# Where the mixing stage hands over to the routed tiles: six moved pieces of a fused two-layer kernel

## The chip, the cores and the metric

The kernel runs on one core of a Trainium2 chip. Every time is device time in microseconds of that core, for one execution. The engines are named as in the profile: PE is TensorE (PEld its weight loads), DVE is VectorE, ACT is ScalarE, POOL is GpSimd, SP is SyncE, whose queue issues most transfers (SPq). Each engine runs its own list of instructions in the written order, and semaphores tie the lists together.

## What is computed

32 sequences of 256 tokens with 128 channels (8192 tokens) go through two layers. In the reference, cut to its core:

```python
x = x + attn(layernorm(x))                      # 16 heads
h = layernorm(x)
x = x + h + 0.3 * (mlp_sel(h) @ Wo + bo)       # one expert per sequence, chosen by its last token
prev = scan over time: state' = x_t + state * d # "RWKV" mixing
v_in, r_in = mixes of x and prev
x = x + sigmoid(r_in @ Wr.T) * ((v_in @ Wv.T) @ Wo.T)
logits = ln(x) @ router_w.T + router_b; top 2 of 8 experts per token
x = x + sum over the two: gate_e * (gelu(ln_e(x) @ w1_e.T + b1_e) @ w2_e.T + b2_e)
```

The last line is the routed part: each of the 16384 (token, expert) pairs is computed once, in tiles of 256 rows that belong to one expert.

## The kernel before

The tokens are cut into 16 groups of 512 (GROUPS, `g`). After attention comes the mixing stage, a software pipeline: in step `k` (0 to 18) each engine works at several groups at once. Of the order on DVE in step `k` (lines 1623 to 1647) these matter here: `ffn_residual(k-2)`, `places(k-6)` (rows for the routed pairs), `norm_stats(1, k-2)`, `rwkv_residual(k-4)` with its statistics, `rsqrts(k)` (a chain of small "root" instructions, each waiting for the last), `scan(k-3)` (L1435), then `best_two(k-5)` (the top two, L1472 to L1491). `scan(g)` needs the transposed input YT of the same group, which ACT copies out of PSUM in the same step (`turned`, L1211); PE's `values_gates(g)` (L1796, L1797) needs the scan, and in its middle it issues `ranks(g-2)` (L1818, L1819), which needs the mask that `best_two(g-2)` writes (L1485). ACT's TH (L1229), DVE's MM (L1448) and X (L1452) follow `values_gates`.

Then come 71 routed tiles. In slot `s` PE runs `expert_turn(s)` (L1902, two transposes of loaded rows into one PSUM bank), `expert_first(s-1)` (L1910, eight matmul records with ACT's Gelu, L1303, behind) and `expert_second(s-2)` (L1920, sixteen). DVE runs `expert_turned(s)` (L1661, the copy out of the bank, before which PE cannot turn the next tile), `targets(s-2)` (L1668) and `results_out(s-2)` (L1675, L1679). The last two groups' routing is spread over slots 0 to 5. SP loads rows and weights of tile `j` into a ring of five places (L1067, L1068): tile `j` may be loaded when `results_out(j-5)` is done. POOL scatters normed tokens to `sorted_rows` in DRAM (L1165) and finished rows to `results` (L1173).

Which expert and rows a tile has is planned twice. The first 16 tiles (EARLY) come from the groups done so far. For the rest, `rows_of_rest` on DVE in slot 5 (L1569 to L1580, semaphore `planned`) is spread by PE with `spread_plan` in slot 6 (L1853), `find_tiles` on DVE works on it in slot 6 (L1588 to L1595), PE turns the lists in slot 7 (`turn_lists`, L1858) and DVE writes them in slot 7 (`list_tiles`, L1601). The end of each expert's rows must hold pads: eight transfers of `empty`, 130 KB each (L1105). SP issues them in one block after tile 15's load, first reading all eight row numbers (L1102), and waits for all of them, for the lists and for every scatter before it loads tile 16 (L1106 to L1108). At the end the results come back in nine parts, each as two transfers (k = 0 and 1, L1080), which DVE adds to X (L1685, L1687).

Of the kernel before, what the change touches and what calls it, by code (L numbers as in the profile page):

```python
# [13 lines left out]
P = 128  # L14
# [36 lines left out]
TOP = 2  # L51
# [793 lines left out]
def mixers_and_experts(nc, chip, X, ident, sorted_rows, tile_expert, tile_row, tables, routed, ring, t, out):  # L845
# [35 lines left out]
    with ExitStack() as ctx:  # L881
# [141 lines left out]
        def _(sp):  # L1023
# [47 lines left out]
                for i in range(OUTS):  # L1071
                    sp.wait_ge(returned[i], SUB * 16 * ((tiles - 1 - i) // OUTS + 1))

            def load_results(c):
                first, n, needs = PARTS_BACK[c]
                all_returned(needs)
                if c >= len(Y):
                    sp.wait_ge(added, c - len(Y) + 1)
                for k in range(TOP):
                    sp.dma_start(Y[c % len(Y)][:, k, 0:n * C], results.rearrange("(k p t) c -> p k (t c)", k=TOP, p=P)[  # L1080
                        :, k, first * C:(first + n) * C]).then_inc(y_in[c % len(Y)], 16)

# [14 lines left out]
            for j in range(EARLY):  # L1097
                load(j)


            sp.wait_ge(planned, ROWS_B)
            firsts = [sp.value_load(headi[0:1, e:e + 1], min_val=0, max_val=ER * CAP - E_SLOTS) for e in range(ER)]  # L1102
            sp.wait_ge(pad_set, 2)
            for row in firsts:
                sp.dma_start(sorted_rows[bass.ds(row, E_SLOTS), :].rearrange("(n p) c -> p n c", p=P), empty[:, :, :])\  # L1105
                    .then_inc(pads_in, 16)  # L1106
            sp.wait_ge(listed, 4)
            sp.wait_ge(pads_in, 16 * ER)  # L1108
            all_scattered(sp, GROUPS - 1)
# [8 lines left out]
            for c in (5, 6):  # L1118
                store(c)
            for c in (7, 8):  # L1120
                load_results(c)
            for c in (7, 8):
                store(c)
            sp.wait_ge(x_out, 16 * len(PARTS_BACK))
# [62 lines left out]
        def _(act):  # L1187
# [119 lines left out]
            for s in range(SLOTS):  # L1307
                if tile(s - FIRST):
                    expert_gelus(s - FIRST)
                if s == 0:  # L1310
                    turned(g - 1, zt_full, PO, ZT, zt_out, lg_full, 1)
                    copy(g - 1)
                    shares(g - 2)
                    act.wait_ge(scales, GROUPS + 4)
                    act.wait_ge(scattered[g % ZBUFS], scattered_by(g - ZBUFS))
                    apply(2, g + 4, ZX[:, g % ZBUFS, 0, :, 0:C], zn)
                if s == 2:
                    turned(g, zt_full, PO, ZT, zt_out, lg_full, 1)
                    copy(g)
                    shares(g - 1)  # L1320
                if s == 4:
                    shares(g)

        @block.vector
        def _(dve):
# [297 lines left out]
            for k in range(STEPS):  # L1623
                if valid(k):
                    norm_stats(0, k)
                if valid(k - 2):
                    ffn_residual(k - 2)
                if valid(k - 6):
                    places(k - 6)
                if valid(k - 2):  # L1630
                    norm_stats(1, k - 2)
                if valid(k - 4):
                    rwkv_residual(k - 4)
                    norm_stats(2, k - 4)
                if k == PLAN_A + 8:
                    list_tiles(0, EARLY, PT0, SEGS_A, 1)
                if norms(k):
                    rsqrts(k)
                if valid(k - 3):
                    scan(k - 3)  # L1640
                if valid(k - 5):
                    best_two(k - 5)
                if k * FOLD < ER:
                    for e in range(k * FOLD, min(ER, (k + 1) * FOLD)):
                        fold(e)
                if k == PLAN_A + 6:
                    rows_of_first()
                if k == PLAN_A + 7:
                    find_tiles(0, EARLY, PT0, SEGS_A, VA)
# [1 line left out]
            g = GROUPS - 1  # L1651
            places(g - 2)
            rwkv_residual(g)
            norm_stats(2, g)
            rsqrts(g + 4)

            def expert_turned(j):
                dve.wait_ge(t2_full, j + 1)
# [30 lines left out]
            for s in range(SLOTS):  # L1689
                if tile(s):  # L1690
                    expert_turned(s)
                if s == 1:
                    best_two(g - 1)
                if s == 2:
                    places(g - 1)
                if s == 3:
                    best_two(g)
                if s == 4:
                    places(g)
                if tile(s - SECOND):  # L1700
                    targets(s - SECOND)
                    results_out(s - SECOND)
                if s == 5:
                    rows_of_rest()
                if s == 6:
                    find_tiles(1, NT - EARLY, PO, SEGS, VB)
                if s == 7:
                    list_tiles(1, NT - EARLY, PO, SEGS, 3)
                if s in ADD_AT:
                    add_results(ADD_AT.index(s))  # L1710
# [4 lines left out]
        def _(pe):  # L1715
# [209 lines left out]
            for s in range(SLOTS):  # L1925
# [9 lines left out]
                    pe.wait_ge(yt_out, GROUPS)  # L1935
                if s == 3:
                    router(g)
                if s == 6:
                    pe.wait_ge(zt_out, GROUPS)
                    spread_plan(1, NT - EARLY, PO, VB, VB.shape[1])  # L1940
                if tile(s - FIRST):
# [3 lines left out]
                    route_turn(g)  # L1945
                if s == 4:
                    ranks(g)
                if s == 7:
                    turn_lists(1, NT - EARLY, PO)
                if s == EARLY + SECOND:  # L1950
                    pe.wait_ge(listed, 4)
                if tile(s - SECOND):
                    expert_second(s - SECOND)


def network(nc, t, out):
# [49 lines left out]
```

## Time and profile before

| | |
|---|---|
| median of three runs | 1084.76 us (1082.04 to 1085.47) |
| profiled execution | 1084.04 us, its span 1082.3 us |
| PE busy | 940.1 us, 87% |
| DVE busy | 726.9 us, 67% |
| ACT busy | 656.5 us, 61% |
| POOL busy | 518.1 us, 48% |

The span runs from the first to the last instruction; some 1.7 us lie around it. The busy share is over the whole span, and the engines' shares differ much from stage to stage: attention takes until about 467 us, mixing until about 765 us, and the routed tiles the rest. The granted clock is given as a share of 2.4 GHz, with only 2.4 and 1.2 GHz granted, so a mean of 0.66 is a mixture of both.

### The profile page before, as it was taken

The page shows a single profiled execution, that of the slowest core. Times are in us where ns is not written, and L with a number is a line of the kernel's source. Part 1 is how long each engine was busy: PE and PEld are TensorE (multiplying, and loading weights), DVE is VectorE, ACT ScalarE, POOL GpSimd, SP SyncE. Part 2 cuts the span into 40 slices and gives each one's busy share as a digit, 9 for nine tenths or more (in the row PEclk, how much of TensorE's full clock was granted, in tenths as well). Part 3 has the DMA queues.
Part 4 walks back from the last instruction along what each step waited for, and adds up shares of the span by engine and source line. Part 5 has one row for each costly group of instructions (what it writes and reads, how often), then busy time and mean ns, then how long its engine had stood idle before and what let it go on. Part 6 is the DMA issues. An engine that isn't in the chain of part 4 may idle for free.

```text
span 1082.3 us, 24777 instructions
## 1 busy us (share of the span) xinstructions
PE 940.1 (87%) x7911; PEld 667.1 (62%) x7911; DVE 726.9 (67%) x2128; ACT 656.5 (61%) x1433; POOL 518.1 (48%) x808
## 2 busy tenths in 40 slices
PE   2799999999999999827999999984789699999992
PEld 0244444444544454326877777773679599999992
DVE  6788889889899989114278888988643133343444
ACT  2178888888888888713378877783434244444440
POOL 5666566666655550000002555554577255555552
PEclk9789999999999999966599989997799899999997
DMA  7322222222222220063012222211345444466865
GB/s 199 89 61 62 63 62 63 64 68 76 73 64 78 68 71 3 2 189 120 20 42 75 72 68 86 67 60 43 129 134 164 140 150 149 164 202 207 279 205 190
DMA packets 90795, 111.50 MB, mean 103 GB/s; under 512 B 13524, under 2 KB 67914, under 8 KB 90608
## 3 DMA queue, kind: packets, MB, share of 16 engines
q1 hardware_dynamic: 81600, 92.61, 28.2%
q0 software_dynamic: 8640, 16.93, 4.8%
q8 instruction: 68, 1.11, 0.4%
q10 hardware_dynamic: 432, 0.39, 0.2%
q14 instruction: 55, 0.45, 0.1%
HBM read 29.65 MB, written 23.09 MB: 49 GB/s over the span
## 4 chain that ended last, share of the span: by engine, by line
PE 33%; DVE 16%; issue 3%; DMA 2%; SPq 2%; ACT 1%; POOL 0%; DVEq 0%; POOLq 0%; ACTq 0%
PE mix_bpt L1920 11%; PE mix_bph L1910 6%; PE mix_bpvg L1910 5%; DVE mix_stat L1380 2%; PE mix_bpt L1902 1%; DVE mix_ST L1435 1%; PE mix_bpo L1777 1%; PE mix_bpm L1847 1%; PE mix_bpvg L1796 1%; PE mix_bph L1764 1%; PE mix_bpo L1779 1%; PE mix_bpvg L1797 1%; DVE X L1452 1%; DVE mix_MM L1448 1%; SPq L1028 1%
## 5 line engine op out<-in xcount | busy, mean ns | idle before, releaser
L590 DVE TENSOR_REDUCE attn_NM<-attn_smax 128x2 f32<-128x512 f32 x512 | 325.6, 683 | 43.9 <-PE attn_smax L720 41.6
L515 ACT ACTIVATE attn_PR<-attn_score 128x512 f32<-128x512 f32 x512 | 278.1, 598 | 58.8 <-PE attn_score L736 56.5
L1165 POOL DMA_INDIRECT sorted_rows<-mix_ZX,mix_SI x128 | 127.0, 992 | 205.5 <-issue 154.1
L1173 POOL DMA_INDIRECT results<-mix_YS,mix_IT x142 | 141.3, 995 | 128.4 <-DVE mix_IT L1668 84.9
L720 PE MATMUL attn_smax<-attn_KP,attn_QP 64*128 64x256 bf16 x1024 | 170.8, 279 | 15.1 <-DMA attn_KP<-attn_edge 12.5
L736 PE MATMUL attn_score<-attn_QP,attn_KP 64*128 64x256 bf16 x1024 | 165.3, 273 | 11.5 <-DVE attn_NM L590 8.8
L1303 ACT ACTIVATE mix_W<-mix_bph,attn_L 128x256 f32<-128x256 f32 x142 | 60.4, 474 | 160.7 <-PE mix_bph L1910 160.7
L736 PEld LDWEIGHTS attn_score<-attn_QP,attn_KP 64*128 64x128 bf16 x1024 | 70.8, 94 | 114.4 <-ACT attn_PR L515 82.4
L1920 PEld LDWEIGHTS mix_bpt<-attn_W2T,mix_W 128*128 128x128 f32 x1136 | 137.7, 192 | 5.2 <-issue 1.7
L1920 PE MATMUL mix_bpt<-attn_W2T,mix_W 128*128 x1136 | 138.6, 275 | 1.3 <-DVE mix_YB L1675 0.7
L768 PE MATMUL attn_pv<-attn_PR,attn_V 128*32 128x256 f32 x2048 | 136.8, 385 | 2.6 <-ACT attn_PVS L523 2.0
L1675 DVE TENSOR_TENSOR mix_YB<-mix_bpt,attn_L 128x256 f32<-128x256 f32 x71 | 30.1, 424 | 158.9 <-PE mix_bpt L1920 156.3
L720 PEld LDWEIGHTS attn_smax<-attn_KP,attn_QP 64*128 64x128 bf16 x1024 | 70.0, 95 | 30.5 <-issue 14.4
L768 PEld LDWEIGHTS attn_pv<-attn_PR,attn_V 128*32 128x32 f32 x2048 | 54.0, 109 | 51.6 <-issue 23.7
L1910 PE MATMUL mix_bph<-mix_GXT,attn_L 128*128 128x256 f32 x284 | 76.1, 392 | 0.0
L1910 PE MATMUL mix_bpvg<-mix_GXT,attn_L 128*128 128x256 f32 x284 | 75.0, 388 | 0.0
L1303 ACT ACTIVATE mix_W<-mix_bpvg,attn_L 128x256 f32<-128x256 f32 x142 | 64.5, 474 | 1.7 <-PE mix_bpvg L1910 1.7
L1796 PE MATMUL mix_bpvg<-mix_WM,mix_YT 128*128 128x256 f32 x128 | 46.5, 448 | 17.3 <-DVE mix_ST L1435 17.2
L1910 PEld LDWEIGHTS mix_bpvg<-mix_GXT,attn_L 128*128 128x128 f32 x284 | 55.7, 196 | 8.1
L1910 PEld LDWEIGHTS mix_bph<-mix_GXT,attn_L 128*128 128x128 f32 x284 | 50.1, 197 | 4.2 <-DVE mix_GXT L1661 0.2
L426 POOL CAST attn_S<-attn_F 128x512 bf16<-128x512 f32 x31 | 18.9, 611 | 62.6 <-ACT attn_F L485 62.6
L1777 PE MATMUL mix_bpo<-mix_W,mix_G 128*128 128x128 f32 x256 | 47.8, 312 | 0.6 <-ACT mix_G L1220 0.5
(316 smaller groups left out, 1611.2 us busy)
## 6 DMA issues: line engine op xcount, KB each, us to landing
attn_L<-attn_WX SPq DMA_DIRECT2D x71, 322.0 KB, 2.8
attn_QP<-attn_S SPq DMA_DIRECT2D x96, 128.0 KB
attn_KP<-attn_S SPq DMA_DIRECT2D x93, 128.0 KB
attn_W2raw<-sorted_rows SPq DMA_DIRECT2D x71, 130.0 KB, 2.2
mix_W<-attn_L SPq DMA_DIRECT2D x32, 257.0 KB
attn_w_raw<-results SPq DMA_DIRECT2D x14, 512.0 KB, 4.8
attn_w_raw<-in_L_ffn_w SPq DMA_DIRECT2D x16, 256.0 KB, 6.3
out<-X SPq DMA_DIRECT2D x7, 512.0 KB, 4.2
```

The costliest lines, as they stand in the source:

```text
L515: nc.scalar.activation(PR[:, n % PRB, :], SC[n % SCB][:, :], ACT.Exp).then_inc(exp_out, 1)
L590: nc.vector.tensor_reduce(NM[:, k % NMB, :, h ^ 1], PM[n % SCB][:, :].rearrange("p (t m) -> p t m", t=TPB), AX.X, ALU.max, negate=True).th ...
L720: return nc.tensor.matmul(PM[(g * UNITS + w) % SCB][:, t * SEQ:(t + 1) * SEQ], QP[at:at + HALF, g % BUFS, j, tile_cols(b * TPB + t)], KP[a ...
L736: return nc.tensor.matmul(SC[(g * UNITS + u) % SCB][:, m * SEQ:(m + 1) * SEQ], KP[at:at + HALF, g % BUFS, j, tile_cols(b * TPB + m)], QP[a ...
L768: mm = nc.tensor.matmul(PV[c * VW:(c + 1) * VW, x * SEQ:(x + 1) * SEQ], V[:, g % 2, b * TPB + m, h, :], PR[:, (done + h % OCT) % PRB, m * ...
L1165: nc.gpsimd.indirect_dma_start(out=sorted_rows, out_offset=bass.IndirectOffsetOnAxis(ap=SI[:, g % ZBUFS, n, i:i + 1], axis=0), in_=ZX[:, g ...
L1173: nc.gpsimd.indirect_dma_start(out=results, out_offset=bass.IndirectOffsetOnAxis(ap=IT[:, j % OUTS, n:n + 1], axis=0), in_=YS[:, j % OUTS, ...
L1303: nc.scalar.activation(HG[:, j % 2, n, :], XH[n], ACT.Gelu, bias=We[:, j % TURN, H + n:H + n + 1])\
L1777: nc.tensor.matmul(PO[:, tile_cols(n)], G[:, b, f, i * P:(i + 1) * P], W0[:, g % 2, b, F + f * C:F + (f + 1) * C], start=(f == 0), stop=False)
L1796: nc.tensor.matmul(out, YT[:, tile_cols(n)], WM[:, 0, :, :].rearrange("p a c -> p (a c)"), start=True, stop=False)
L1910: nc.tensor.matmul(XH[n], We[:, j % TURN, n * P:(n + 1) * P], GT_[:, j % 2, :], start=True, stop=True)\
L1920: mm = nc.tensor.matmul(XY[:, i * P:(i + 1) * P], HG[:, j % 2, n, i * P:(i + 1) * P], W2T[:, bass.ds(e, 1), n * P:(n + 1) * P].rearrange(" ...
```

## The change

Six pieces move; no arithmetic is added or dropped.

1. In steps 16 to 18 DVE's `scan(k-3)` stands right after `places(k-6)`, before the statistics, the residual and the roots.
2. DVE's statistics and roots of the last group (`norm_stats(2, 15)`, `rsqrts(19)`) stand after the copy of tile 0 (`expert_turned(0)`).
3. PE's `spread_plan` moves from slot 6 to 7 and `turn_lists` from slot 7 (before `expert_second`) to 8 (after it); DVE's `find_tiles` from slot 6 to 7 and `list_tiles` from 7 to 9. `rows_of_rest` stays in slot 5.
4. SP issues one pad after each of the loads of tiles 8 to 15; the wait for `planned` stands before the first.
5. Of the last two parts that come back, SP issues only k = 0.
6. ACT waits for all results and issues k = 1 of these two parts.

```diff
             for j in range(EARLY):
                 load(j)
-            sp.wait_ge(planned, ROWS_B)
-            firsts = [sp.value_load(headi[0:1, e:e + 1], ...) for e in range(ER)]
-            sp.wait_ge(pad_set, 2)
-            for row in firsts:
-                sp.dma_start(sorted_rows[bass.ds(row, E_SLOTS), :]..., empty[:, :, :]).then_inc(pads_in, 16)
+                e = j - (EARLY - ER)
+                if e >= 0:
+                    sp.wait_ge(planned, ROWS_B)
+                    sp.wait_ge(pad_set, 2)
+                    row = sp.value_load(headi[0:1, e:e + 1], ...)
+                    sp.dma_start(sorted_rows[bass.ds(row, E_SLOTS), :]..., empty[:, :, :]).then_inc(pads_in, 16)
             sp.wait_ge(listed, 4)
             sp.wait_ge(pads_in, 16 * ER)
...
             for c in (7, 8):
-                load_results(c)
+                load_results(c, (0,))
...
+            for i in range(OUTS):                     # on ACT, at the end
+                act.wait_ge(returned[i], SUB * 16 * ((NT - 1 - i) // OUTS + 1))
+            for c in (7, 8):
+                act.wait_ge(added, c - len(Y) + 1)
+                nc.scalar.dma_start(Y[...][:, 1, 0:n * C], results...[:, 1, ...]).then_inc(y_in[c % len(Y)], 16)
...
                 if valid(k - 6):                      # DVE, mixing
                     places(k - 6)
+                if valid(k - 3) and k >= GROUPS:
+                    scan(k - 3)
...
-                if valid(k - 3):
+                if valid(k - 3) and k < GROUPS:
                     scan(k - 3)
...
             rwkv_residual(g)
-            norm_stats(2, g)
-            rsqrts(g + 4)
...
                     expert_turned(s)                  # DVE, routed tiles
+                if s == 0:
+                    norm_stats(2, g)
+                    rsqrts(g + 4)
...
-                if s == 6:
+                if s == 7:
                     find_tiles(1, NT - EARLY, PO, SEGS, VB)
-                if s == 7:
+                if s == 9:
                     list_tiles(1, NT - EARLY, PO, SEGS, 3)
...
-                if s == 6:                            # PE
+                if s == 7:
                     pe.wait_ge(zt_out, GROUPS)
                     spread_plan(1, NT - EARLY, PO, VB, VB.shape[1])
...
-                if s == 7:
-                    turn_lists(1, NT - EARLY, PO)
...
                     expert_second(s - SECOND)
+                if s == 8:
+                    turn_lists(1, NT - EARLY, PO)
```

The order on DVE in step 17 of the mixing stage, before, from the last instruction of `places` (the row numbers SI) to the residual X:

```order
L1515 CAST mix_SI<-mix_slot 128x8
L1380 BN_STATS mix_stat<-X 128x6 x4
L1448 SCALAR_TENSOR_TENSOR mix_MM<-mix_TH,mix_bpvg 128x256 x2
L1452 TENSOR_TENSOR X<-mix_MM,X 128x512
L1380 BN_STATS mix_stat<-X 128x6 x4
```

The same place after the change (lines are those of the changed kernel; ST is the scan's output):

```order
L1526 CAST mix_SI<-mix_slot 128x8
L1446 SCALAR_TENSOR_TENSOR mix_ST<-mix_decb,mix_YT 128x256 x2
L1391 BN_STATS mix_stat<-X 128x6 x4
L1459 SCALAR_TENSOR_TENSOR mix_MM<-mix_TH,mix_bpvg 128x256 x2
L1463 TENSOR_TENSOR X<-mix_MM,X 128x512
L1391 BN_STATS mix_stat<-X 128x6 x4
```

The scan's two instructions now stand ahead of the statistics, the residual, the roots and the mask of the same step; before they stood between the roots and the mask.

The order on SP behind the load of an early tile, before (rows of `sorted_rows` and weights of the tile, then the numbers of the next tile):

```order
L1068 DMA attn_L<-attn_WX 128x644
L161 TENSOR_LOAD tile_expert
L161 ISA x2
L165 TENSOR_LOAD tile_row
L165 ISA x2
L1067 ISA
L1067 DMA attn_W2raw<-sorted_rows 128x260
```

The same place after the change, behind the load of tile 8 and of each tile up to 15:

```order
L1068 DMA attn_L<-attn_WX 128x644
L1104 TENSOR_LOAD mix_headi
L1104 ISA x2
L1105 ISA
L1105 DMA sorted_rows<-mix_empty 128x2x130
L161 TENSOR_LOAD tile_expert
L161 ISA x2
L165 TENSOR_LOAD tile_row
L165 ISA x2
L1067 ISA
L1067 DMA attn_W2raw<-sorted_rows 128x260
```

One read of a row number and one transfer stand between two loads; before, eight reads and eight transfers stood behind the load of tile 15.

The order on PE around the spread of the second plan, before (slots 6 and 7: bpt is the bank of the turned rows, bph and bpvg the first products, bpo the plan's bank):

```order
L1902 MATMUL mix_bpt<-ident,attn_W2raw 128x128 x2
L1853 MATMUL mix_bpo<-mix_VB,mix_ones 55x82
L1910 MATMUL mix_bph<-mix_GXT,attn_L 128x256 x2
L1910 MATMUL mix_bpvg<-mix_GXT,attn_L 128x256 x2
```

The same slots after the change, with the first instruction of slot 7's end:

```order
L1916 MATMUL mix_bpt<-ident,attn_W2raw 128x128 x2
L1867 MATMUL mix_bpo<-mix_VB,mix_ones 55x82
L1924 MATMUL mix_bph<-mix_GXT,attn_L 128x256 x2
L1924 MATMUL mix_bpvg<-mix_GXT,attn_L 128x256 x2
L1928 TENSOR_LOAD tile_expert
```

The rows read alike, but the first group stands in slot 6, behind `expert_second(3)`, and the second in slot 7, behind `expert_second(4)`: one whole tile's work later.

## Rows read from the trace of the kernel before

**Rows 1.** Busy time by stretch: engine busy us (instructions), PEclk, DMA share, GB/s.

```profile
838.00:849.00 11.00, 0.83 (x5) 0.72 (x4) 0.85 (x2) 0.00 (x0) 2.37 (x3) 0.66 0.55 118
868.00:1058.00 190.00, 189.74 (x1317) 178.60 (x1316) 74.69 (x213) 86.43 (x203) 100.41 (x101) 1.00 0.60 198
```

**Rows 2.** Timeline of SP, PE, 828 to 854 us: start, length, instruction, idle before.

```profile
828.06 0.34 SPq L1067 DMA_DIRECT2D attn_W2raw<-sorted_rows  x1
...
834.22 0.38 PE L1902 MATMUL mix_bpt<-ident,attn_W2raw 128*128 128x128 f32 x2
...
834.80 4.35 SPq L1105 DMA_DIRECT2D sorted_rows<-mix_empty  x8
...
848.28 0.69 PE L1902 MATMUL mix_bpt<-ident,attn_W2raw 128*128 128x128 f32 x2 [10.17 <-DMA attn_L<-attn_WX]
...
853.81 0.38 PE L1902 MATMUL mix_bpt<-ident,attn_W2raw 128*128 128x128 f32 x2
```

**Rows 3.** Chain of waits, 838 to 844 us: start, length, piece.

```profile
843.74 0.28 SPq L161
```

**Rows 4.** The pads' line L1105: time from issue to landing.

```profile
DMA to landing us min/median/max: 2.3/4.1/4.9
```

**Rows 5.** Timeline, slots 6 to 9 on PE.

```profile
793.04 0.38 PE L1902 MATMUL mix_bpt<-ident,attn_W2raw 128*128 128x128 f32 x2
797.33 0.49 PE L1853 MATMUL mix_bpo<-mix_VB,mix_ones 1*55 1x82 f32 x2 [3.91 <-DVE mix_VB L1580]
797.75 2.08 PE L1910 MATMUL mix_bph<-mix_GXT,attn_L 128*128 128x256 f32 x4
...
805.35 0.25 PE L1858 MATMUL mix_bpo<-ident,mix_found_at 55*1 55x55 f32 x2 [0.46 <-DVE mix_found_at L1595]
...
811.83 0.38 PE L1902 MATMUL mix_bpt<-ident,attn_W2raw 128*128 128x128 f32 x2
```

**Rows 6.** Timeline of DVE and ACT in step 16.

```profile
721.48 0.16 DVE L1518 COPY mix_HD<-mix_SX 1x8 f32<-1x8 f32 x1
...
723.59 0.56 ACT L1211 COPY mix_YT<-mix_bpt 128x512 f32<-128x512 f32 x1
...
728.26 1.27 DVE L1435 TENSOR_TENSOR_SCAN mix_ST<-mix_decb,mix_YT 128x256 f32<-128x256 f32 x2
```

**Rows 7.** The same, steps 17 and 18, with PE.

```profile
737.52 0.17 DVE L1515 CAST mix_SI<-mix_slot 128x8 uint32<-128x8 f32 x1
...
738.09 0.56 ACT L1211 COPY mix_YT<-mix_bpt 128x512 f32<-128x512 f32 x1
...
751.13 0.17 DVE L1515 CAST mix_SI<-mix_slot 128x8 uint32<-128x8 f32 x1
...
753.60 0.56 ACT L1211 COPY mix_YT<-mix_bpt 128x512 f32<-128x512 f32 x1
...
758.31 1.22 PE L1796 MATMUL mix_bpvg<-mix_WM,mix_YT 128*128 128x256 f32 x2 [4.13 <-DVE mix_ST L1435]
...
761.89 0.23 PE L1818 MATMUL mix_bpm<-mix_M,mix_trib 128*128 128x32 bf16 x1
```

**Rows 8.** Timeline of the hand-over, slots 0 to 2.

```profile
765.42 0.69 DVE L1452 TENSOR_TENSOR X<-mix_MM,X 128x512 f32<-128x512 f32 x1
...
770.21 0.41 DVE L1661 COPY mix_GXT<-mix_bpt 128x256 f32<-128x256 f32 x1
...
776.59 0.47 ACT L1303 ACTIVATE mix_W<-mix_bpvg,attn_L 128x256 f32<-128x256 f32 x1 [0.38 <-PE mix_bpvg L1910]
...
779.03 1.95 PE L1920 MATMUL mix_bpt<-attn_W2T,mix_W 128*128 x16
```

**Rows 9.** Timeline of POOL: the last scatter to sorted_rows.

```profile
824.31 0.96 POOL L1165 DMA_INDIRECT sorted_rows<-mix_ZX,mix_SI  x1 [0.30 <-DVE mix_YS L1679]
```

**Rows 10.** Timeline of SP at the end of the span.

```profile
1070.08 1.83 SPq L1080 DMA_DIRECT2D attn_w_raw<-results  x4
```

**Rows 11.** Chain of waits, end of the span.

```profile
1070.47 4.74 DMA attn_w_raw<-results
```

More of the change, by code:

```diff
@@ L1072, in all_returned, with load_results @@
                     sp.wait_ge(returned[i], SUB * 16 * ((tiles - 1 - i) // OUTS + 1))
-            def load_results(c):
+            def load_results(c, choices=range(TOP)):
                 first, n, needs = PARTS_BACK[c]
@@ L1078, in load_results @@
                     sp.wait_ge(added, c - len(Y) + 1)
-                for k in range(TOP):
+                for k in choices:
                     sp.dma_start(Y[c % len(Y)][:, k, 0:n * C], results.rearrange("(k p t) c -> p k (t c)", k=TOP, p=P)[
@@ L1098, in _ @@
                 load(j)
-            sp.wait_ge(planned, ROWS_B)
-            firsts = [sp.value_load(headi[0:1, e:e + 1], min_val=0, max_val=ER * CAP - E_SLOTS) for e in range(ER)]
-            sp.wait_ge(pad_set, 2)
-            for row in firsts:
-                sp.dma_start(sorted_rows[bass.ds(row, E_SLOTS), :].rearrange("(n p) c -> p n c", p=P), empty[:, :, :])\
-                    .then_inc(pads_in, 16)
+                e = j - (EARLY - ER)
+                if e >= 0:
+                    sp.wait_ge(planned, ROWS_B)
+                    sp.wait_ge(pad_set, 2)
+                    row = sp.value_load(headi[0:1, e:e + 1], min_val=0, max_val=ER * CAP - E_SLOTS)
+                    sp.dma_start(sorted_rows[bass.ds(row, E_SLOTS), :].rearrange("(n p) c -> p n c", p=P), empty[:, :, :])\
+                        .then_inc(pads_in, 16)
             sp.wait_ge(listed, 4)
@@ L1322, in _ @@
                     shares(g)
+            for i in range(OUTS):
+                act.wait_ge(returned[i], SUB * 16 * ((NT - 1 - i) // OUTS + 1))
+            for c in (7, 8):
+                first, n, _ = PARTS_BACK[c]
+                act.wait_ge(added, c - len(Y) + 1)
+                nc.scalar.dma_start(Y[c % len(Y)][:, 1, 0:n * C], results.rearrange("(k p t) c -> p k (t c)", k=TOP, p=P)[
+                    :, 1, first * C:(first + n) * C]).then_inc(y_in[c % len(Y)], 16)
         @block.vector
```

## The prediction

> **What bounds the kernel now.** I read the page first: PE is busy for 940 us of 1082, so a saving counts only where PE stands still or waits behind another engine. Then the busy time by stretch. In the long run of routed tiles PE has no idle time at clock 1.00, and between 838 and 849 us it does almost nothing, at 0.66 [rows 1]. Then the timeline around that hole. PE turns tile 15 at 834.22, tile 16 only at 848.28 after 10.17 us without work, and tile 17 at 853.81 [rows 2]. The reader is to see the cause in the same rows: SP issues the eight pads in a block from 834.80, and by the chain of waits reads the numbers of tile 16 only at 843.74, when the last pad has landed [rows 3]. A second, smaller hole stands at the second plan [rows 5], and the stretch before the first tile is a chain between DVE, PE and ACT with the waits of [rows 6 to 8]. The steady period of a tile is (834.22 - 811.83) / 6 = 3.73 us [rows 2, 5]. I take the edits in the order of their size.
>
> **Pads between loads.** From the turn of tile 15 to that of tile 17 there are 19.59 us where two periods are 7.46 [rows 2]. The difference, 12.1 us, is the whole price of the hole: 10.2 idle, and some 2 in which the products run at half clock behind it.
> What may stay of it: a load of an early tile is issued 834.22 - 828.06 = 6.16 us ahead of its turn and needs, with its two issues, as long as load 16 did, 848.28 - 845.1 = 3.2 us (845.1 is 843.74 and 1.4 for the reads), so it has 3.0 to spare. SP needs in one period a load (1.0), the reads for the next (1.4) and now a pad: between the load of tile 15 (over at 829.1) and 834.80 it read eight numbers, 0.7 each, and eight pads took 4.35, 0.54 each [rows 2]. That makes 3.7 of 3.73 us: SP becomes almost full, but the 3.0 hide the rest. The first pad has to wait for the plan, which is there at 797.3 [rows 5], while the load of tile 9 is not due before then either.
> The last pad is issued 829.1 + 0.9 = 830.0 and lands after 2.3 to 4.1 us [rows 4], so at 832.3 to 834.1. Reads and load add 1.4 + 3.2, which gives 836.9 to 838.7, and tile 16 is due at 834.22 + 3.73 = 837.95. So 0 to 0.7 us stay; I take 0.3. The long ones among the eight were queued behind one another; now they stand a period apart.
> The scatters are the other thing that tile 16 waits for. POOL starts the last at 824.31 [rows 9]. POOL works without a break there, so the last scatter does not come earlier when the tiles do. With the start of its work 2.4 us later (below) it is at 826.7, lands by some 830, and in the new time tile 16 needs it by 834.5 - 4.6 = 829.9. That is just enough. The term is -12.1 + 0.3 = **-11.8**, with bounds -12.1 and -10.
>
> **The plan a tile later.** Before, PE stands in slot 6 until `rows_of_rest` is over: 3.91 us of idle ahead of the spread, and the eight products behind it run from 797.75 to 801.0 instead of 1.7 us, which is half clock [rows 5]. In slot 7 the turned lists cost another 1.2 with the restart behind them (805.35 to 806.2, and 0.46 before). From the turn of tile 6, 793.04, to that of tile 9, 811.83, there are 18.8 us; three periods are 11.2 [rows 5].
> In the new order PE does the rest of slot 6 first, 3.73 us, and is at tile 7's turn at 796.8. That turn needs DVE's copy of tile 6, which still stands behind `rows_of_rest` and ends at about 797.65. So 0.9 stays, then 0.5 for the spread, then tile 7's slot. `find_tiles` (1.5 us of DVE) now has the whole of slot 7 and ends before `expert_second(6)` does, so the turned lists cost only their 0.25. The turn of tile 9 comes at 793.04 + 11.2 + 0.9 + 0.5 + 0.25 = 805.9 to 806.1. The term is 806.1 - 811.8 = **-5.7**, bounds -4 (the copy later than thought) and -6.3. `list_tiles` in slot 9 is still six slots ahead of its use.
>
> **Scan first.** This is the edit that speaks against the change. The scan needs YT, and ACT writes YT late in the step. In step 16 DVE ends `places` at 721.64, but YT is there at 723.59 + 0.56 = 724.15, and the scan stood at 728.26 [rows 6]: moved up, it makes DVE stand for 2.5 us. DVE had no idle time there, so its roots and masks slide by that. In step 17 the gap between `places` (737.69) and YT (738.65) is 1.0 [rows 7]; both slide alike, so the wait is there again. The mask of group 12 is then 3.5 later, PE's `ranks(12)` waits for it in the middle of `values_gates(14)`, and YT(15) slides by 2.8 (full clock) to 4.2 (half clock). In step 18 `places` ends at 751.30 and YT at 754.16 [rows 7]. With their slides, 3.5 and 2.8 to 4.2, the wait is 2.2 to 3.6. DVE stands 5.7 to 7.1 us in the three steps.
> What is won: PE can start `values_gates(15)` when the scan is done, not at 758.31. But in its middle stands `ranks(13)`, at 761.89 [rows 7], which waits for the mask of group 13, 0.8 us earlier on DVE and now 5.7 to 7.1 later. The gain ends there. The second half then runs at half clock after the wait, 3.6 us as the first half did (758.31 to 761.89) [rows 7], where it took 2.4. So X of the last group, over at 766.11 [rows 8], is 6 to 7.5 us later; I take +6.5.
>
> **Copy ahead.** Behind X stood statistics and roots, until the copy of tile 0 at 770.21 [rows 8], 4.1 us. With the copy first PE gets tile 0 at once. Then the roots end 6.9 us later than before, ACT norms group 15 (1.65) and starts the Gelu of tile 0, whose four instructions now run back to back, because PE's products are long done: they end at 770.3 + 6.9 + 1.7 + 1.9 = 780.8. Before, the last began at 776.59 and ended at 777.06, held by PE [rows 8]. So 3.7 there, and `expert_first(1)`, `ranks(14)` and `route_turn(15)` behind it bring `expert_second(0)` to about 781.4, against 779.03 [rows 8]. Both edits together: **+2.4**, bounds +1.2 and +3.5.
>
> **The end.** SP issued four transfers in 1.83 us [rows 10] and DVE waited 4.74 us for the first part [rows 11]. With k = 1 on ACT's queue its issue is about 0.5 earlier. The term is **-0.3**, bounds -0.5 and +0.3 (the last part's transfer now competes with it).
> The Trainium skill (DMA: Bandwidth & Descriptors, "Issuing engines are not separate DMA queues") says that transfers of all issuing engines run on the same 16 DMA engines, and that a second issuer saves only the time to initiate. By that rule -0.5 is the most; a second queue that really doubled the rate would bring 4.74 / 2 = 2.4. No row shows two queues at once.
>
> **Sum.** -11.8 - 5.7 + 2.4 - 0.3 = -15.4. The profiled execution took 1084.04, so 1068.6; it stands 0.7 under the median of the three runs (1084.76), within their spread, and I give 1068.8. After tile 16 PE is the bound with no idle time [rows 1], so what is won there arrives at the end.
>
> **Rivals.**
> A. The scan costs nothing: DVE does not stand, because YT comes earlier than the rows say or the roots hide it. Then copying ahead gives its 3.9 (X 766.11 to the copy 770.21) and half a microsecond more: the sum is -11.8 - 5.7 - 4.4 - 0.3 = -22.2, 1062 us. Against it stand three rows in which YT is written after `places` [rows 6, 7]. Chance 0.10.
> B. Most of the pads' hole goes, but POOL takes its place. It is backlogged by the time of tile 16 [rows 9]; each microsecond that its scatters land later than I think moves tile 16 by one, and `targets` waits for finished rows in the same queue. With 3 to 6 us of it: 1072 to 1075. Chance 0.15.
> C. Slower: loads starve behind pads. If a pad in front of a load delays it by P, tiles 9 to 16 lose P - 3.0 about once in three slots (a load hangs on the slot three before its turn), 8/3 times. To eat 15.4 us P must be 8.8 us; at P = 9, 1085.1 or more. The eight pads together took 843.74 - 834.80 = 8.9 us, or 1.1 each, and the slowest landed in 4.9 [rows 2 to 4], so P should be 1 to 2. Chance 0.03.
> The Trainium skill (DMA: Bandwidth & Descriptors, "Queues, rings and completion order") says that on each DMA engine descriptors are consumed in ring order, so a load does stand behind the pad issued before it. By that rule P is the pad's own time, and the sum stays as it is.
> D. The plan's move brings less, because PE then waits in slot 7 or 8: up to 3 us back, 1070 to 1072, and inside the range.
>
> **How the numbers follow.** My forecast with D inside has 0.72, A 0.10, B 0.15, C 0.03. Its own bounds are -12.1 - 6.3 + 1.2 - 0.5 = -17.7 and -10 - 4 + 3.5 + 0.3 = -10.2, so 1066.3 to 1073.8. For 8 in 10 I reach down halfway to A and up into B: 1063.5 to 1075. A measurement of this kernel tells about 0.3%, 3.3 us, from no change: faster by more 0.96 (all but C and an edge of B), within 0.01, slower 0.03.
>
> **What would show it.** Right: no idle time of 10 us on PE near tile 16, and single pads on SP a period apart; one spread of the plan behind tile 7's turn with an idle time under 1.5 us; DVE idle ahead of the scan in steps 16, 17 and 18, ended by ACT's YT, 2.5, 1 and 2 to 4 us, and PE idle ahead of `ranks`; tile 0's copy right behind X, but X about 6 us later. Wrong: a wait of 2 us or more ahead of tile 16's turn, ended by pads or scatters; turns of tiles 9 to 15 that wait for a load; no idle time ahead of the scans.

## The result and the profile after

| | before | after |
|---|---|---|
| median | 1084.92 us (4 runs) | 1075.8 us (4 runs, 1073.5 to 1076.13) |
| profiled execution, span | 1084.04, 1082.3 us | 1076.06, 1074.3 us |
| PE busy | 940.1 us | 941.9 us |

The ratio is 0.9917, with a 95% interval of 0.9894 to 0.9939: faster by 9 us, or 0.8%. The forecast was 1068.8 and the range ended at 1075, so the sign was right and the size was not. Of 15.4 us little more than half came.

To see where, I cut both traces at the same instructions: the last turn of normed rows for the mixing (PE, step 16), the end of X of the last group, the first `expert_second`, and the turns of tiles 9 and 17.

| stretch, us | before | after | difference | forecast |
|---|---|---|---|---|
| last turn of mixing to X of group 15 | 45.15 | 53.24 | +8.1 | +6.5 |
| X to the first `expert_second` | 12.92 | 11.44 | -1.5 | -4.1 |
| from there to the turn of tile 9 | 32.80 | 27.72 | -5.1 | -5.7 |
| turn of tile 9 to that of tile 17 | 41.98 | 33.49 | -8.5 | -11.8 |
| turn of tile 17 to the end of the execution (the 1.7 us outside the span included) | 230.23 | 230.24 | 0.0 | -0.3 |

That is -7.0; the other 1.0 of the profiled 8.0 is an earlier start of the first stretch (719.93 for 720.96), before the first moved piece. That point stands between 717.5 and 722.5 us in the traces of this document, so causes are read from the stretches and not from the totals alone.

The first stretch, in the timeline of the changed kernel (columns as in [rows 2]; the idle time before an instruction and its releaser in brackets), DVE and PE in steps 16 to 18:

```profile
723.21 1.27 DVE L1446 TENSOR_TENSOR_SCAN mix_ST<-mix_decb,mix_YT 128x256 f32<-128x256 f32 x2 [3.20 <-ACT mix_YT L1213]
...
733.75 0.19 PE L1832 MATMUL mix_bpm<-mix_M,mix_trib 128*128 128x32 bf16 x1 [3.57 <-DVE mix_M L1496]
...
740.45 0.69 DVE L1446 TENSOR_TENSOR_SCAN mix_ST<-mix_decb,mix_YT 128x256 f32<-128x256 f32 x1 [1.35 <-ACT mix_YT L1213]
...
751.00 0.21 PE L1832 MATMUL mix_bpm<-mix_M,mix_trib 128*128 128x32 bf16 x1 [3.96 <-DVE mix_M L1496]
...
758.03 0.69 DVE L1446 TENSOR_TENSOR_SCAN mix_ST<-mix_decb,mix_YT 128x256 f32<-128x256 f32 x1 [4.04 <-ACT mix_YT L1213]
...
767.74 0.21 PE L1832 MATMUL mix_bpm<-mix_M,mix_trib 128*128 128x32 bf16 x1 [3.89 <-DVE mix_M L1496]
```

The reader is to see a loop. DVE stands 3.20, 1.35 and 4.04 us for YT, 8.6 in all; the mask M, which it writes later in the same step, is late by that, and PE stands for it in the middle of its products; ACT's next YT is late in turn. The half clock behind PE's wait adds to that: in step 17 YT is written 6.4 us behind the first matmul that reads the mask (751.00 to 757.38), and 4.5 us before the change (749.11 to 753.60). Before, DVE never waited for YT in these steps [rows 6, 7].

The hand-over to the tiles, the same view:

```profile
777.81 0.42 DVE L1672 COPY mix_GXT<-mix_bpt 128x256 f32<-128x256 f32 x1
...
778.37 0.41 PE L1916 MATMUL mix_bpt<-ident,attn_W2raw 128*128 128x128 f32 x2 [1.56 <-DVE mix_GXT L1672]
...
780.08 2.05 PE L1924 MATMUL mix_bph<-mix_GXT,attn_L 128*128 128x256 f32 x4 [1.29 <-ACT mix_W L1305]
...
781.91 1.91 PE L1924 MATMUL mix_bpvg<-mix_GXT,attn_L 128*128 128x256 f32 x4
...
784.61 2.69 PE L1934 MATMUL mix_bpt<-attn_W2T,mix_W 128*128 x16
```

Tile 0 is copied at once behind X, but the copy of tile 1 (777.81) stands behind the roots, PE waits, and its next products run at half clock: four of them take 2.05 and 1.91, and the first `expert_second` 2.69 where it took 1.95 [rows 8]. (The lengths of neighbouring rows overlap; from the first of the eight to the next instruction it is 3.54 us, 780.08 to 783.62, and 1.73 before, 776.77 to 778.50.)

The second plan, PE:

```profile
804.09 0.41 PE L1916 MATMUL mix_bpt<-ident,attn_W2raw 128*128 128x128 f32 x2 [0.84 <-DVE mix_GXT L1672]
...
804.43 0.34 PE L1867 MATMUL mix_bpo<-mix_VB,mix_ones 1*55 1x82 f32 x2
...
812.14 0.25 PE L1872 MATMUL mix_bpo<-ident,mix_found_at 55*1 55x55 f32 x2
```

One idle time of 0.84 in place of 3.91 and the restart behind it, and none ahead of the turned lists [rows 5].

Around the pads, first SP's and PE's timeline, then what SP waited for between 800 and 850 us (waiter, releaser, us in all, times, longest):

```profile
833.66 0.41 SPq L1105 DMA_DIRECT2D sorted_rows<-mix_empty  x1
...
838.88 0.34 SPq L1067 DMA_DIRECT2D attn_W2raw<-sorted_rows  x1
...
842.03 0.33 PE L1916 MATMUL mix_bpt<-ident,attn_W2raw 128*128 128x128 f32 x1 [2.64 <-DMA attn_L<-attn_WX]
```

```profile
SPq L1012 <- DMA sorted_rows<-mix_empty: 3.2, 1, 3.2
SPq L1104 <- DVE mix_VB L1591: 1.7, 1, 1.7
SPq L1066 <- DVE mix_YS L1690: 1.3, 2, 1.1
```

The hole of 10.17 us ahead of tile 16 [rows 2] is now 2.64, and its cause is still the last pad. Between 803 and 833 us the chain of waits runs almost only through SP. One of its periods (start, length, piece; the register steps, of up to 0.16, left out):

```profile
815.50 0.33 SPq L1067
...
816.00 0.53 SPq L1068
...
816.63 0.27 SPq L1104
...
817.34 0.42 SPq L1105
...
817.80 0.70 SPq L161
...
818.79 0.44 SPq L165
...
819.72 0.34 SPq L1067
```

From load to load 4.22 us, without a wait in between, where PE needs a tile every 3.73. The page of the changed kernel has nothing of this: it shows PE at 87% before and 88% after.

### The profile page after: what moved, and what is told of

Read it like the earlier page. It is cut to its first block, busy times and chain, and to the rows that moved or that the text cites. A ratio compares the mean times of both kernels' runs of the same rounds, so it can differ in the third digit from the quotient of the medians.

```text
span 1074.3 us, 24788 instructions
## 1 busy us (share of the span) xinstructions
PE 941.9 (88%) x7911; PEld 665.6 (62%) x7911; DVE 726.1 (68%) x2128; ACT 655.3 (61%) x1433; POOL 517.1 (48%) x808
## 3 DMA queue, kind: packets, MB, share of 16 engines
q8 instruction: 68, 1.11, 0.4%
## 4 chain that ended last, share of the span: by engine, by line
PE 29%; DVE 18%; SPq 3%; issue 3%; DMA 2%; ACT 1%; POOL 0%; DVEq 0%; POOLq 0%; ACTq 0%
PE mix_bpt L1934 10%; PE mix_bph L1924 5%; PE mix_bpvg L1924 5%; DVE mix_stat L1391 3%; DVE mix_ST L1446 1%; PE mix_bpt L1916 1%; PE mix_bpm L1861 1%; PE mix_bpvg L1810 1%; DVE X L1463 1%; PE mix_bpo L1791 1%; PE mix_bph L1778 1%; DVE mix_MM L1459 1%; PE mix_bpvg L1811 1%; SPq L1028 1%; DVE X L1452 1%
## 5 line engine op out<-in xcount | busy, mean ns | idle before, releaser
L407 POOL TENSOR_SCALAR attn_XN<-X,attn_mv,attn_ny 128x128 f32<-128x128 f32 x60 | 47.0, 794 | 1.6
```

The lines of the kernel that those rows point to most:

```text
L407: nc.gpsimd.tensor_scalar(XN[:, t, :], X[:, g * TPG + t, :], mv[:, t, 0:1], ny[:, NEWTON, t:t + 1], ALU.subtract, ALU.mult).then_inc(xn_do ...
```

## The experiments

The four large pieces were each made alone. Then the scan's move was taken out of the changed kernel, the pads were changed in two ways, and the copy's move was taken out last; pieces 5 and 6, the end, were not tried alone. All kernels were timed together with the kernel before (medians 1082.26, 16 runs, and 1083.17, 17 runs; for experiment 7 1083.27, 13 runs). The changed kernel's 1075.8 comes from another round, in which before had 1084.92, so kernels are compared by their ratios to before. Stretches are those of the table above, from one profiled execution each.

**1. The scan alone.** The kernel before, with

```diff
                     places(k - 6)
+                if valid(k - 3) and k >= GROUPS:
+                    scan(k - 3)
...
-                if valid(k - 3):
+                if valid(k - 3) and k < GROUPS:
                     scan(k - 3)
```

> The kernel before with the scan first in steps 16 to 18 and nothing else. Theory (the scan makes DVE stand for ACT's YT): DVE idle ahead of the scan of 2.5 to 4 us, 1 to 1.5 and 2.5 to 4 in the three steps, PE waiting some 4 us for each mask, and the last group's X about 8 us later after the start of values_gates(12) than in the kernel before; the time 5 to 8 us above before. Rival (the late X of the changed kernel came from elsewhere, the scan only takes PE's waits away): no change or 1 to 3 us below before.

Measured: 1094.24 us (5 runs), ratio 1.0104 [1.0075, 1.0134]: slower by 11 us, more than the 5 to 8 expected, while the waits came as expected. The stretch up to X is 53.26 for 45.15, +8.1 as in the changed kernel. Behind X the other stretches add 1.1 in the trace (12.30, 34.20 and 42.32 for 12.92, 32.80 and 41.98), and the rest of the 11 is not explained. Its waits between 700 and 780 us, on the two engines of the loop:

```profile
PE mix_bpm L1820 <- DVE mix_M L1485: 12.2, 4, 4.0
...
DVE mix_ST L1435 <- ACT mix_YT L1211: 8.7, 3, 4.1
...
PE mix_bpvg L1798 <- DVE mix_MM L1448: 4.8, 2, 2.7
```

The same waits of the kernel before:

```profile
PE mix_bpvg L1796 <- DVE mix_ST L1435: 12.9, 5, 6.7
```

So the edit did take away the wait that it is aimed at, 6.7 us of PE for the scan at the longest, and put another of the same size in its place, with 8.7 us of DVE on top. PE's wait for MM in the first list is a link that the prediction did not have: PE cannot start `values_gates` when the scan is done, because DVE's MM of the group before must first have read the bank, and that stands behind the scan in the new order. It costs what it costs without any of the other edits.

**2. The copy alone.** The kernel before, with the last group's statistics and roots behind `expert_turned(0)`:

```diff
             rwkv_residual(g)
-            norm_stats(2, g)
-            rsqrts(g + 4)
...
                     expert_turned(s)
+                if s == 0:
+                    norm_stats(2, g)
+                    rsqrts(g + 4)
```

> The kernel before with the copy of tile 0 ahead of the last statistics and roots, and nothing else. Theory: PE gets tile 0 four us earlier, and the Gelu, which waits for the roots, ends up to 3.7 us earlier if PE keeps its clock; 2 to 4 us below before. Rival (PE waits for DVE's second copy and for the Gelu, and falls to half clock in expert_first(1), as it did in the changed kernel): 0 to 1.5 us below before.

Measured: 1083.27 us (11 runs), ratio 1.001 [0.9992, 1.0027]: no gain that the runs can tell, neither the 2 to 4 us below before of the theory nor, at the median, the rival's 0 to 1.5. X to the first `expert_second` is 10.01 for 12.92, so 2.9 are won there; from there to tile 9 it is 34.53 for 32.80 and to tile 17 42.56 for 41.98, and 2.3 are given back. The timeline of this kernel at the plan shows where:

```profile
793.20 0.48 PE L1854 MATMUL mix_bpo<-mix_VB,mix_ones 1*55 1x82 f32 x2 [3.90 <-DVE mix_VB L1580]
...
797.18 2.95 PE L1921 MATMUL mix_bpt<-attn_W2T,mix_W 128*128 x16
```

PE waits the same 3.90 as in [rows 5], so the wait itself takes nothing back: DVE's plan came earlier too. The loss is in what runs behind a wait. From the spread to the turn of tile 7 it is 6.77 us at a granted clock of 0.55 (793.20 to 799.97), and before 5.45 at 0.69 (797.33 to 802.78); `expert_second` takes 2.95 there for 1.95. From the turn of tile 16 to that of tile 17 it is 6.33 at 0.58 for 5.53 at 0.68. Another 0.4 is the first `expert_second` with what follows it. Why the slow stretch is longer behind an equal wait is open.

**3. The pads alone.** The kernel before, with the diff's piece 4 only.

> The kernel before with the pads between the loads, and nothing else. Theory (SP is full: a load with its reads and a pad with its read take about 4.3 us where a tile takes 3.73, so the loads slip by 0.5 each and the last pad comes late): SP's loads of tiles 10 to 15 4.2 to 4.3 us apart, an excess of 2 to 4 us left from the turn of tile 9 to that of tile 17, the time 8 to 10 us below before. Rival (POOL's scatters hold tile 16): the same time but with tile 16's load released by a scatter to sorted_rows, and the loads 3.7 apart.

Measured: 1074.72 us (6 runs), ratio 0.993 [0.9906, 0.9955]. Tile 9 to tile 17 takes 30.67 for 41.98: -11.3, close to the -11.8 of the prediction, and 0.8 above eight periods where the expectation had 2 to 4. The total fell by 7.5 us (4.9 to 10.2), a little less than the 8 to 10 expected. PE at tile 16:

```profile
838.92 0.44 PE L1904 MATMUL mix_bpt<-ident,attn_W2raw 128*128 128x128 f32 x2 [0.60 <-DMA attn_L<-attn_WX]
```

SP is as full here: its loads of tiles 10 to 15 (809.60 to 830.01) are 20.41 / 5 = 4.08 apart, and in the changed kernel (811.30 to 831.76) 4.09. But PE still stood at the plan in slots 6 and 7, and SP could issue the first pad (798.22) and load 9 (804.31) in that time. So load 10 goes out at 809.60, 6.16 us ahead of its turn at 815.76; in the changed kernel it is 811.30 for 816.12, 4.82 us ahead. That is 1.3 of the 2.8 us between the two stretches (30.67 and 33.49). Most of the rest is the landing of the last pad, by the chains (start, us from issue to landing) here and in the changed kernel:

```profile
831.90 2.44 DMA sorted_rows<-mix_empty
```

```profile
833.66 3.74 DMA sorted_rows<-mix_empty
```

The two gains are therefore not independent: the plan's edit takes away the pause in which the pads' edit could run ahead. Why the last pad landed 1.3 later is not shown. One rival was not tested: POOL's last scatter starts 7.4 us ahead of that pad here (824.50) and 3.4 ahead in the changed kernel (830.30), and may slow it.

**4. The plan alone.** The kernel before, with the four moved calls of piece 3.

> The kernel before with only the plan's spread, search and lists moved to later slots. Theory: 27 to 27.5 us instead of 32.8 from expert_second(0) to the turn of tile 9, and none of it given back behind, because tile 16 waits for pads that come just as much earlier: 5 to 6 us below before. Rival (tile 16 is released by scatters, which POOL's backlog ties to the start of the tiles): the gain is given back, within 1.5 us of before.

Measured: 1078.19 us (10 runs), ratio 0.9957 [0.9939, 0.9975]. About 5 us of it arrive in the total, as expected, so the gain is not given back. First `expert_second` to tile 9: 26.99 for 32.80, -5.8, where -5.7 was forecast. In the changed kernel the stretch is 27.72; the 0.7 more is the slow first `expert_second` shown above (2.69 for 1.95), which belongs to the scan and the copy.

**5. The changed kernel without the scan's move** (the diff of experiment 1 the other way round).

> The changed kernel with the scan back between roots and mask, and nothing else. Theory: X of the last group 7 to 8.7 us earlier, and the time 5 to 8 us below the changed kernel's 1075.8, so 1068 to 1071. Rival (the move of the scan was paid back by PE's earlier start, the loss is the copy's): within 2 us of 1075.8.

Measured: 1068.68 us (5 runs), ratio 0.9854 [0.9821, 0.9888], for 0.9917 of the changed kernel; the intervals do not meet. The first stretch is back at 45.27, X to the first `expert_second` is 10.24 for 11.44, and the pads' stretch is the same 33.42, with the same wait:

```profile
834.81 0.44 PE L1914 MATMUL mix_bpt<-ident,attn_W2raw 128*128 128x128 f32 x2 [2.84 <-DMA attn_L<-attn_WX]
```

So the late load 16 has nothing to do with the scan. The run says nothing of the scatters, since they moved with the tiles: the last one starts 18.0 us behind the turn of tile 9 here (823.14) as in the changed kernel (830.30).

**6. SP relieved.** The changed kernel, with half of the pads, number and transfer, on ACT in slots 6, 8, 9 and 11; the other four stay behind loads 8, 10, 12 and 14:

```diff
-                if e >= 0:
+                if e >= 0 and e % 2 == 0:
+                    pad(sp, nc.sync, e)
...
+                if s in (6, 8, 9, 11):            # on ACT
+                    act.wait_ge(planned, ROWS_B)
+                    act.wait_ge(pad_set, 2)
+                    pad(act, nc.scalar, 2 * (6, 8, 9, 11).index(s) + 1)
```

> The changed kernel with four of the eight pads (every second one) read and issued by ACT in slots 6, 8, 9 and 11, the other four by SP after the loads of tiles 8, 10, 12 and 14. Theory (SP is full): SP's loads of tiles 9 to 15 on average 3.7 us apart, no wait for tiles 14 to 16 but up to 0.7 us, so 33.5 us from the turn of tile 9 to that of tile 17 become 29.8 to 30.6, and the time is 3 us below the changed kernel. Rival (the pads' bytes, or POOL's scatters, hold tile 16, whoever issues the pads): 33 us or more stay between these turns, with the load of tile 16 released by a pad or a scatter.

Measured: 1072.09 us (4 runs), ratio 0.9904 [0.9876, 0.9932]. Tile 9 to 17 takes 29.91, which is 8 x 3.74 and nothing more. PE at tiles 15, 16 and 17, without an idle time:

```profile
833.70 0.38 PE L1924 MATMUL mix_bpt<-ident,attn_W2raw 128*128 128x128 f32 x2
...
837.43 0.38 PE L1924 MATMUL mix_bpt<-ident,attn_W2raw 128*128 128x128 f32 x2
...
841.16 0.38 PE L1924 MATMUL mix_bpt<-ident,attn_W2raw 128*128 128x128 f32 x2
```

The same eight transfers with the same bytes go out, and all 3.6 us (33.49 - 29.91) are gone. The scatters, the cause of rival B, stand as they did (the last one starts at 829.29, 18.0 behind the turn of tile 9), and PE waits for nothing. They are not far from it: load 16 goes out at 833.42, 4.1 us behind that start, and its tile is turned 4.0 later, where load 16 of the changed kernel needed 3.15. The medians of this kernel and of the changed one (1072.09 and 1075.8) differ by 3.7, but their ratios (0.9904 and 0.9917) have intervals that overlap almost wholly, so the gain is shown by the stretch and not by the total.

The Trainium skill (DMA: Bandwidth & Descriptors, "Issuing engines are not separate DMA queues") says that a second issuing engine saves only the sequencer's time of initiating a transfer, which is usually small beside the transfer. The trace agrees that this time is what is saved, but it was not small here: 1.27 us for a pad with its number (0.85 and 0.42), on an engine that was the bound, and moving half of it was worth 3.6 us; at the end of the kernel, where the transfer bounds, it was worth nothing (below).

**7. SP relieved in another way.** The changed kernel, with all eight numbers read in one go behind load 8, then one pad a load, all on SP:

```diff
-                if e >= 0:
+                if e == 0:
                     sp.wait_ge(planned, ROWS_B)
                     sp.wait_ge(pad_set, 2)
-                    row = sp.value_load(headi[0:1, e:e + 1], ...)
-                    sp.dma_start(sorted_rows[bass.ds(row, E_SLOTS), :]...
+                    firsts = [sp.value_load(headi[0:1, n:n + 1], ...) for n in range(ER)]
+                if e >= 0:
+                    sp.dma_start(sorted_rows[bass.ds(firsts[e], E_SLOTS), :]...
```

> The changed kernel, but the eight row numbers of the pads are read by SP in one batch behind the load of tile 8; the eight pads stay on SP's queue, one behind each load from tile 8 on, with the same bytes in the same places. Theory (SP's own work sets the period of 4.27 us between loads): behind load 9 a period has a load and a pad without the reads, so the loads come every 3.7 us or less and the stretch from the turn of tile 9 to that of tile 17 falls from 33.5 to 29.9 to 31 us; the batch costs eight reads of 0.3 to 0.7 us once, 2.4 to 5.6 us, of which up to 1 or 2 us may show at tiles 9 and 10. In all 1 to 3.5 us under the changed kernel, 1072.5 to 1075. Rival (the bytes of the pads stand ahead of the loads in the queue and delay what is loaded): the reads do not matter, the loads land as late as before and the stretch stays at 33 us or more, the time at 1075.8.

Measured: 1076.52 us (10 runs, 1070.43 to 1081.04), ratio 0.9943 [0.9921, 0.9965], no better than the changed kernel (0.9917), where 1072.5 to 1075 was expected: the time was a miss. The mechanism did what the theory says: the loads from 809.93 to 832.44 are 3.75 apart (22.51 / 6) for 4.27, and tile 16 comes without an idle time. PE's turns of tiles 9, 12 and 16:

```profile
813.42 0.44 PE L1917 MATMUL mix_bpt<-ident,attn_W2raw 128*128 128x128 f32 x2 [1.22 <-DMA attn_L<-attn_WX]
...
826.62 0.44 PE L1917 MATMUL mix_bpt<-ident,attn_W2raw 128*128 128x128 f32 x2 [1.79 <-DMA attn_L<-attn_WX]
...
841.61 0.44 PE L1917 MATMUL mix_bpt<-ident,attn_W2raw 128*128 128x128 f32 x2
```

The price of the batch shows at tile 9, as expected (1.22), and a third piece that neither theory had at tile 12. The chain there:

```profile
821.27 5.31 DMA attn_L<-attn_WX
```

That load took 5.31 us where load 16 of the changed kernel took 2.62. Load 12 goes out 3.9 us ahead of the turn that was due at 824.67, as in the changed kernel (819.72 for 823.58), so such a slow transfer reaches PE in either. Why it was slow is open: a pad is right ahead of it in the queue, but one is ahead of the other loads too. The stretch is 31.98, between both expectations, and the one ahead of it, from the first `expert_second` to tile 9, is 29.04 for 27.72: together 61.0 for 61.2, which is why the total stays. The reads are thus shown to be what set SP's period; that the pads' bytes cost nothing is not shown.

**8. Without the scan, with split pads.** Experiments 5 and 6 together.

> The changed kernel with the scan back behind the roots and with the pads split between SP and ACT as in the run before. If both causes are right and independent: 3 us below the changed kernel with the scan back (1068.7), about 1065.5. If the earlier tiles now meet POOL's backlog (last scatter lands later than tile 16's load is due): 1067 to 1068.5, with SP waiting for sorted_rows.

Measured: 1063.93 us (6 runs, 1062.36 to 1067.42), ratio 0.9829 [0.9806, 0.9853]. This is below both kernels, and the gains add up: the stretches are 45.24, 10.41, 27.05 and 29.91, where experiment 5 has 45.27 and 10.24 in the first two and experiment 6 has 29.91 in the last. The new last wait is the one that rival B named, SP's wait ahead of load 16:

```profile
SPq L1013 <- DMA sorted_rows<-mix_ZX,mix_SI: 2.4, 1, 2.4
```

It is SP that waits 2.4 us for scatters, not PE: the load still comes in time, and the 1067 to 1068.5 us of that case did not come.

**9. The same without the copy's move.**

> The same without the copy of tile 0 ahead of the last roots (statistics and roots first, as before). If copying ahead is worth its gain up to expert_second(0) (10.2 against 12.9 us behind X): 2.5 to 3 us above the run with it. If the gain is given back in the slots behind it, as the run with the copy alone suggests (it was 0.1% above before): within 1 us of it.

Measured: 1065.19 us (5 runs), ratio 0.9838 [0.9815, 0.9861]. X to the first `expert_second` is 13.00 for 10.41, and the stretches behind it are alike (26.99 and 29.91), so the copy is worth 2.6 us in the trace. The totals differ by 1.3 us, between the two expectations, and their intervals overlap widely: that the 2.6 arrive at the end is not shown.

## Why the prediction missed

Two terms missed, by 4.2 us (scan and copy) and by 3.3 us (pads). The steps that failed are the size of the scan's loop, the clock of tile 1's products behind the copy, and the price of SP's reads.

**Scan first: the mechanism right, the size off.** The steps were all there: DVE waits for YT in three steps, the mask slides, PE waits in the middle of `values_gates`, the second half runs at half clock. The prices were 2.5, 1.0 and 2.2 to 3.6 us on DVE; measured were 3.20, 1.35 and 4.04. I took the gap between `places` and YT from the rows of before. But 3.20 in step 16 stands where [rows 6] give 2.5, and YT(15), which I let slide by 2.8 to 4.2, slid by 4.8 (757.38 - 719.93 = 37.45 for 753.60 - 720.96 = 32.64): PE's wait in one step (3.57, 3.96, 3.89) makes YT of the next one late, and the granted clock is lower behind it (mean 0.63 from 740 to 760 us and 0.67 from 760 to 780; before 0.67 and 0.75), so PE's work ahead of the next YT is slower too. The term was +8.1 for X, outside the +6 to +7.5 that I gave, and it was the largest single loss. Without it the changed kernel is at 1068.68, which is by accident the forecast figure.

**Copy ahead: this step failed.** I let the products of tile 1 run at full clock, since before they did. Before, the slow eight were those of tile 0, behind PE's long wait for its copy (2.05 and 1.91 from 772.79). Now tile 0's are fast (1.11 and 1.03 from 774.84), but then PE stands 1.56 and 1.29 us, and the eight of tile 1 take 3.96 us for 2.06, `expert_second(0)` 2.69 for 1.95. From the first of the eight to the next instruction it is 3.54 for 1.73, and the ranks and transposes behind them take 0.99 for 0.53: 2.3 of the 2.6 between -1.5 and -4.1. The other 0.3 is that PE can start the eight only when the Gelu has read their bank (the idle time of 1.29), which I had left out. The Gelu itself ended 7.8 us behind X, where I had 8.2. The slow `expert_second(0)` lies behind this stretch: it is the 0.6 by which the next one missed. The half clock did not go away with the wait for tile 0, it moved one tile on. Together with the scan the term was +6.6 for a forecast +2.4.

**The plan: as forecast.** -5.8 alone for -5.7; the idle time of 0.84 at the turn of tile 7 (0.9 forecast) and a turn of the lists without a wait.

**Pads: the hole went, the cover did not hold.** I had SP at 3.7 us for a period of 3.73, with 3.0 to spare. The failed step is the price of the reads. I took 0.7 for a number and 1.4 for the two of the next tile. Measured in the changed kernel: 0.81 to 0.93 for the pad's number with its register steps, 0.42 for the pad, and 1.58 to 1.96 (mean 1.72) for the two numbers; one load's second issue took 1.77 for 0.53. That is 4.09 a period from load 10 to load 15, and with the long issue of load 9 a mean of 4.27, from (831.76 - 806.15) / 6. Six periods at 0.54 over are 3.2 us (1.2 of it the long issue), which is the spare 3.0 used up at tile 15 (tiles 14 and 15 come 0.28 and 0.40 late), and then tile 16 pays for all that follows the last pad: issued 833.66 where I had 830.0, landed 837.40 by the chain (3.74, inside the 2.3 to 4.1 that I gave), reads and load until 842.0 (4.6, as I had it). It was a sum with 0.03 us of margin a period, made of terms known to a tenth: its error over eight periods could be larger than the result, and I gave 10 as the other bound where 8.5 came. The last scatter was not the cause: rival B gave a time near the true one, but SP's wait ahead of load 16 ends with the pad, and experiment 6 removes it with the scatters where they were.

**The end: nothing.** From SP's issue to the first addition it is 5.16 us before (1070.08 to 1075.24). After, both engines issue at once:

```profile
1062.12 0.90 SPq L1080 DMA_DIRECT2D attn_w_raw<-results  x2
1062.13 0.84 ACTq L1332 DMA_DIRECT2D attn_w_raw<-results  x2
...
1067.23 1.23 DVE L1696 TENSOR_TENSOR X<-X,attn_w_raw 128x1024 f32<-128x1024 f32 x1 [8.58 <-DMA attn_w_raw<-results]
```

The issues took 0.9 in place of 1.83 [rows 10], and the data came 5.11 after the first: the transfers bound, and two queues at once did not double their rate. The stretch behind tile 17 changed by 0.0 where I had -0.3, inside my bounds of -0.5 to +0.3; no run tried this piece alone.

The four misses add up: 4.2 (scan and copy), 0.6 (the plan's stretch, the slow first `expert_second`), 3.3 (pads) and 0.3 are 8.4, less the 1.0 of an earlier start 7.4, and 15.4 - 7.4 = 8.0 is what the profiled executions differ by. Rival C has no support: the turns of tiles 9 to 14 stand 3.79, 3.73, 3.73, 3.73 and 4.01 apart, so no load was late by more than the spare until tile 14.

## What to carry to other kernels

Moving an instruction ahead in one engine's list pays only if its own input is there: read when the input is written, and if the reader feeds the writer of the next step, expect it to wait again in the steps that follow (3.20, 1.35 and 4.04 us here), and count what runs at the slower clock behind each wait. A queue's engine that reads numbers and issues transfers has a period like any other, and where the margin is smaller than the error of its terms, moving some of the work to another engine is the safer edit (29.91 us for 33.49 here). Two edits that remove pauses are not independent: the second may need the pause that the first removes.

## What was not expected of the hardware

- The time in which SP reads one number is not a constant. The same instruction took 0.27 to 0.70 us in the changed kernel, and a transfer's issue, 0.53 in nearly every load, took 1.77 once. That was the load of tile 9, behind the first pad; the same load took 1.65 and 1.41 in experiments 5 and 8, so it is not a stray value, and its cause is open. The work of such an engine is better planned by its mean than by its best.
- Loads of the same size in the same order landed after 2.62 and after 5.31 us, with no other cause that the trace names.
- PE's clock fell behind two short pauses close together; from 774.84 to 776.80 it was still 1.00. By stretch, in the changed kernel (columns as in [rows 1]), behind the idle times of 1.56 and 1.29 us and behind that of 0.84 us:

```profile
780.00:784.00 4.00, 3.92 (x12) 3.05 (x13) 1.63 (x10) 2.57 (x7) 2.95 (x4) 0.50 0.15 50
...
804.00:808.00 4.00, 3.91 (x26) 3.46 (x27) 1.18 (x5) 1.71 (x4) 3.09 (x4) 1.00 0.46 120
```

The first is 1.2 GHz throughout and the second 2.4 GHz. At the pads and in the scan's loop I had priced a pause by what runs behind it, at this hand-over not.
